# Third tile's attention by halves of the contraction, in its own two PSUM banks

## What was changed

- The third tile (number 2) is worked in halves of the contraction like the first two. Its sums lie in PSUM banks 6 and 7, its two input parts in a buffer of their own (`A3`, where weight piece 0 was).
- Its load (0.5 MB) is issued ahead of mask pieces 2 and 3 instead of behind weight piece 3, and without a wait. Mask pieces 2 and 3 get other places.
- On TensorE its first half of the contraction stands between `modulation(2)` and `modulation(3)` (output half 0) and behind the second tile's (output half 1). Its second half stands behind `modulation(4)`, `modulation(5)` and the fourth tile's transposes.
- `modulation(2)`, now into bank 4, waits for the third tile's first modulated half. `modulation(4)` and `(5)` go to bank 0 and wait until the first tile's sums are set aside. `modulation(6)` and `(7)` follow tile 4 instead of tile 2, `(8)` and `(9)` tile 6 instead of 5.
- ScalarE takes the square root of tile 5's variance ahead of tile 3's modulation. VectorE does tile 4's statistics ahead of setting tile 1 aside, and tile 5's behind the gate.

The diff, cut to what the text speaks of:

```diff
-    MP = [at(f"mask_piece_{i}", [C // 2, HALF], I32, kb) for i, kb in enumerate((96, 104, ST + 8, ST + 28))]
+    MP = [at(f"mask_piece_{i}", [C // 2, HALF], I32, kb) for i, kb in enumerate((96, 104, 112, 120))]
...
+    A3 = [at(f"attn_in_third_{n}", [C, P], F32R, kb) for n, kb in (("hi", 80), ("lo", 84))]
...
-    MOD_BANK, TURN_BANK, MASK_BANK = (0, 6, 6, 6, 6, 6), {0: 3, 1: 7, 3: 6, 4: 6}, 7
+    MOD_BANK, TURN_BANK, MASK_BANK = (0, 4, 0, 6, 6, 6), {0: 3, 1: 4, 3: 6, 4: 6}, 7
...
+    def attn_bank(t):
+        return 6 if t == 2 else 2 * (t % 2)
+
+    def hi_of(t):
+        return A3[0] if t == 2 else AH[t % 2]
+
+    def lo_of(t):
+        return A3[1] if t == 2 else AL[t % 2]
...
             load_weight(0)
+            load_x(2)
             load_mask(2)
             load_mask(3)
             load_weight(2)
...
             load_wmod(3)
             load_weight(1)
             load_weight(3)
-            sp.wait_ge(mask_step, MASK_STEPS + 2)
-            load_x(2)
             load_x(3)
             load_wmod(4)
...
-                if t >= 3:
+                if t > BY_HALVES:
...
                 else:
-                    act.wait_ge(half_low1, 4)
+                    act.wait_ge(half_low1, 2 * BY_HALVES)
                 modulate(4, HM[0], MODS[0], batch_of(t), modulated1, whole(t))
-                act.wait_ge(attn_done, t - 1)
+                act.wait_ge(attn_done, 1 if t == 4 else t - 1)
...
+            root(0, 2)
             act.wait_ge(mod_read, 2)
             half_input1(0, 0)
             half_input1(0, 1)
+            norm1(2)
+            half_input1(0, 2)
...
-            for t in range(TILES):
-                if t == 1:
-                    start1(3)
-                    input1(2)
-                    start1(4)
-                    input1(3)
-                    start1(5)
-                    root(1, 0)
-                    input1(4)
-                else:
-                    both = t - 2 >= HALF_TILES
-                    if both:
-                        input2(t - 2 - HALF_TILES)
-                    elif t > 4 and t + 1 < TILES:
-                        input1(t + 1)
-                    if t >= 1:
-                        root(1, t - 1)
-                    if both and t + 1 < TILES:
-                        input1(t + 1)
+            start1(3)
+            half_input1(1, 2)
+            start1(4)
+            root(0, 5)
+            input1(3)
+            norm1(5)
+            input1(4)
+            root(1, 0)
+            for t in range(2, TILES):
+                both = t - 2 >= HALF_TILES
+                if both:
+                    input2(t - 2 - HALF_TILES)
+                elif t > 4 and t + 1 < TILES:
+                    input1(t + 1)
+                root(1, t - 1)
+                if both and t + 1 < TILES:
+                    input1(t + 1)
...
+            ln1_sums(2)
             split_weight(0)
             half_low_part1(0, 0)
+            ln1_factors(2)
             sum_mask(2)
             half_low_part1(0, 1)
...
+            half_low_part1(0, 2)
             split_weight(2)
...
-            ln1(2)
             ln1(3)
             set_aside(0)
-            low_part1(2)
+            half_low_part1(1, 2)
+            ln1(4)
             set_aside(1)
             gate(0)
-            ln1(4)
             ln1(5)
             low_part1(3)
             residual_sum(0)
             residual_norm(0)
+            low_part1(4)
...
-                    if m == 2:
-                        pe.wait_ge(rows_read, 2)
+                    if m == 1:
+                        pe.wait_ge(half_modulated1, half_at(0, 2))
+                    elif m == 2:
+                        pe.wait_ge(gated, 1)
                     elif m == 3:
-                        pe.wait_ge(gate_step, 2)
+                        pe.wait_ge(gated, 3)
...
             def attend_half(t, hb):
                 if hb == 0:
                     pe.wait_ge(low1, whole(t))
-                    pe.wait_ge(gated, t - 1)
+                    if t == 4:
+                        pe.wait_ge(gate_step, 1)
+                    else:
+                        pe.wait_ge(gated, t - 1)
...
             attend_first(0, 0, 0)
             attend_first(1, 0, 0)
+            half_turn1(0, 2)
             sum_partitions(1)
             modulation(2)
+            attend_first(2, 0, 0)
             modulation(3)
             attend_first(0, 1, 0)
             turn_mod(1, 1)
             attend_first(1, 1, 0)
             half_turn1(1, 1)
+            attend_first(2, 1, 0)
             attend_first(0, 0, 1)
             attend_first(0, 1, 1)
+            half_turn1(1, 2)
             attend_first(1, 0, 1)
-            turn1(2)
             attend_first(1, 1, 1)
             modulation(4)
             modulation(5)
-            for t in range(2, TILES):
+            turn1(3)
+            attend_first(2, 0, 1)
+            attend_first(2, 1, 1)
+            for t in range(BY_HALVES, TILES):
                 if t + 1 < TILES:
                     turn1(t + 1)
                 attend_half(t, 0)
                 attend_half(t, 1)
-                if t in (4, 7):
-                    turn_mod(t // 3 + 2, t // 3 + 1)
-                for j in {2: (6, 7), 5: (8, 9), 8: (10, 11)}.get(t, ()):
+                if t in (5, 7):
+                    turn_mod(t // 2 + 1, t // 2)
+                for j in {4: (6, 7), 6: (8, 9), 8: (10, 11)}.get(t, ()):
                     modulation(j)
```

More of the change, by code:

```diff
@@ L277, in adaln_kernel, with half_turns, half_at @@
     out_made = sem("out_made")
-    MOD_BANK, TURN_BANK, MASK_BANK = (0, 6, 6, 6, 6, 6), {0: 3, 1: 7, 3: 6, 4: 6}, 7
+    MOD_BANK, TURN_BANK, MASK_BANK = (0, 4, 0, 6, 6, 6), {0: 3, 1: 4, 3: 6, 4: 6}, 7
+    TURN_FROM = {0: 0, 1: QUARTER, 3: 0, 4: 0}
+    BY_HALVES = 3
+    HALF_TURNS = [(0, 0), (1, 0), (0, 1), (0, 2), (1, 1), (1, 2)]
+    def half_turns(half, t):
+        return HALF_TURNS.index((half, t)) + 1
+    def half_at(half, t):
+        return BY_HALVES * half + t + 1
+    def attn_bank(t):
[4 more added lines that the diff above has]
+        return A3[1] if t == 2 else AL[t % 2]
     LN_STEPS, GATE_STEPS = 9, 5
@@ L295, in whole @@
     def whole(t):
-        return t - 1
+        return t - BY_HALVES + 1
     def place2(e):
@@ L533, in _ @@
             load_ga(TPB)
-            load_wmod(8)
             def load_normed(d):
@@ L556, in _ @@
                     sp.dma_start(xn2_d[rows_of(t), :], XN2[t % 2][:]).then_inc(xn2_stored[t % 2], 16)
-                if t == 1:
+                if t == 2:
+                    load_wmod(8)
                     load_wmod(9)
@@ L896, in norm1 @@
                 act.wait_ge(ln1_step, LN_STEPS * (t + 1))
-                if t >= 4:
+                if t >= BY_HALVES + 2:
                     act.wait_ge(turned1, whole(t - 2))
                 elif t >= 2:
-                    act.wait_ge(half_turned, 2 * (t - 1))
+                    act.wait_ge(half_turned, half_turns(1, t - 2))
                 act.activation(XN[t % 2][:], x_slot(t)[:], ACT.Identity, bias=NB[t % 2][:],
@@ L911, in half_input1 @@
             def half_input1(half, t):
-                e = 2 * half + t
                 cs = slice(HALF_C * half, HALF_C * (half + 1))
-                act.wait_ge(half_turned, 2 * t + half + 1)
+                act.wait_ge(half_turned, half_turns(half, t))
                 if t:
-                    act.wait_ge(half_low1, e)
+                    act.wait_ge(half_low1, half_at(half, t) - 1)
                 for c in range(HALF_C * half, HALF_C * (half + 1)):
@@ L921, in half_input1 @@
                 ins.then_inc(half_modulated1, 1)
-                act.wait_ge(half_modulated1, e + 1)
-                act.activation(AH[t][:, cs, :], HM[0][:, cs, :], ACT.Copy).then_inc(half_high1, 1)
+                act.wait_ge(half_modulated1, half_at(half, t))
+                if t == 2:
+                    act.wait_ge(w_lo, weight_at(0))
+                act.activation(hi_of(t)[:, cs, :], HM[0][:, cs, :], ACT.Copy).then_inc(half_high1, 1)
             def input1(t):
                 act.wait_ge(turned1, whole(t))
-                if t >= 3:
+                if t > BY_HALVES:
                     act.wait_ge(low1, whole(t - 1))
                 else:
-                    act.wait_ge(half_low1, 4)
+                    act.wait_ge(half_low1, 2 * BY_HALVES)
                 modulate(4, HM[0], MODS[0], batch_of(t), modulated1, whole(t))
-                act.wait_ge(attn_done, t - 1)
+                act.wait_ge(attn_done, 1 if t == 4 else t - 1)
                 act.activation(AH[t % 2][:], HM[0][:], ACT.Copy).then_inc(high1, 1)
@@ L1013, in _ @@
                     start1(t + 2)
-                if t in (2, 6):
-                    copy_rows(t // 4 + 3)
+                if t in (5, 7):
+                    copy_rows(t // 2 + 1)
                 if t in (2, 4, 7, 8):
@@ L1211, in read_mod @@
                 dve.wait_ge(mod_turned, 2 * ln + s + 1)
```

(39 more changed lines are left out.)

## The program it belongs to

```
mod = (silu(c) @ wmod).reshape(4, 6, 1, -1)
sa, ca, ga, sb, cb, gb = (mod[:, i] for i in range(6))
ga = (2 * (ga >= 0) - 1) * max(abs(ga), 0.25)      # gb likewise
h = layernorm(x) * (1 + ca) + sa                   # x: 4 x 512 x 1024, float32
x = x + ga * (h @ (weight * block_mask).T)         # weight 1024 x 1024, mask by 32 x 32 blocks of an int32 mask
h = layernorm(x) * (1 + cb) + sb
x = x + gb * ffn(h)                                # NF4 weights, 1024 -> 2752 -> 1024, gated with silu
```

## The kernel as it stood

| what | value |
|---|---|
| median time | 1569.68 us |
| profiled execution, its own time | 1569.33 us |
| its span | 1567.6 us |
| TensorE busy | 1539.4 us (98%) |
| VectorE busy | 1029.5 us (66%) |
| ScalarE busy | 989.6 us (63%) |
| TensorE in 0 to 16 us of the span | waits, first matmul at 15.87 us |
| TensorE busy in 49 to 57 us | 6.94 of 8.00 us |
| TensorE busy in 57 to 69 us | 11.98 of 12.00 us |
| TensorE busy in 69 to 130 us | 61.00 of 61.00 us |
| bytes moved in 16 to 69 us | 389 to 410 GB/s in every stretch |
| VectorE: gate's first step begins | 73.14 us |

### One profiled run, no edit

The page is one execution under the profiler, slowest core; times in us unless marked ns, Lnnn a source line. Parts: engine busy times, 40 slices in busy tenths (PEclk is TensorE's granted clock), DMA queues, the critical chain, the costliest instruction groups (busy, mean ns, idle before and its releaser), DMA issues.

```text
span 1567.6 us, 19154 instructions
## 1 busy us (share of the span) xinstructions
PE 1539.4 (98%) x7200; PEld 1269.6 (81%) x7200; DVE 1029.5 (66%) x1486; ACT 989.6 (63%) x1290; POOL 5.5 (0%) x10
## 2 busy tenths in 40 slices
PE   5899999999999999999999999999999999999999
PEld 3688888888888888888888888888888888888887
DVE  5687786555555455547676666666875757956994
ACT  3475676998888888884898988785433432333220
POOL 0000000000000000000000000000000000000000
PEclk9999999999999999999999999999999999999999
DMA  9976423564555445532778787786777868947973
GB/s 368 372 258 228 134 81 138 177 200 166 186 169 187 153 162 180 178 128 97 257 228 252 207 250 208 207 254 171 260 292 272 332 204 302 343 160 268 397 279 122
DMA packets 170139, 345.97 MB, mean 221 GB/s; under 512 B 14752, under 2 KB 65344, under 8 KB 170048
## 3 DMA queue, kind: packets, MB, share of 16 engines
q1 hardware_dynamic: 170048, 344.76, 65.1%
HBM read 249.77 MB, written 94.93 MB: 220 GB/s over the span
## 4 chain that ended last, share of the span: by engine, by line
PE 96%; DMA 2%; DVE 0%; ACT 0%; SPq 0%; issue 0%
PE ps L1916 10%; PE ps L1915 10%; PE ps L1914 10%; PE ps L1988 9%; PE ps L1987 9%; PE ps L1989 9%; PE ps L1925 9%; PE ps L1927 9%; PE ps L1926 9%; PE ps L1832 4%; PE ps L1834 4%; PE ps L1833 4%; DMA wmod<-wmod 2%; PE ps L1789 2%; PE ps L1772 1%; DVE attn_w_lo L1368 0%
## 5 line engine op out<-in xcount | busy, mean ns | idle before, releaser
L861 ACT ACTIVATE w_raw<-w_raw 128x1024 f32<-128x1024 f32 x287 | 304.6, 1061 | 9.1
L1914 PE MATMUL ps<-ffn_in_hi,w_hi 128*128 128x512 f32 x688 | 268.6, 390 | 0.0
L1916 PE MATMUL ps<-ffn_in_hi,w_lo 128*128 128x512 f32 x688 | 267.8, 389 | 0.0
L1915 PE MATMUL ps<-ffn_in_lo,w_hi 128*128 128x512 f32 x688 | 267.7, 389 | 0.0
L1987 PE MATMUL ps<-t_hi,s_hi 128*128 128x512 f32 x616 | 239.6, 389 | 0.0
L1988 PE MATMUL ps<-t_lo,s_hi 128*128 128x512 f32 x616 | 239.6, 389 | 0.0
L1989 PE MATMUL ps<-t_hi,s_lo 128*128 128x512 f32 x616 | 239.6, 389 | 0.0
L1925 PE MATMUL ps<-x_m_hi,stream_hi 128*128 128x512 f32 x604 | 235.0, 389 | 0.0
L1926 PE MATMUL ps<-x_m_lo,stream_hi 128*128 128x512 f32 x604 | 235.0, 389 | 0.0
L1927 PE MATMUL ps<-x_m_hi,stream_lo 128*128 128x512 f32 x604 | 235.0, 389 | 0.0
L1114 ACT ACTIVATE s_hi<-s_raw 128x1408 fp32r<-128x1408 f32 x56 | 77.4, 1383 | 241.2 <-DVE s_raw L1624 192.6
(11 more groups left out here) (136 smaller groups left out, 2078.1 us busy)
## 6 DMA issues: line engine op xcount, KB each, us to landing
s_raw<-h_d SPq DMA_DIRECT2D x96, 704.0 KB, 5.6
stream_raw<-t_d SPq DMA_DIRECT2D x150, 256.0 KB, 3.4
t_d<-combined SPq DMA_DIRECT2D x106, 256.0 KB, 2.6
wmod<-wmod SPq DMA_DIRECT2D x12, 2048.0 KB, 15.3
t_raw<-w_d SPq DMA_DIRECT2D x88, 256.0 KB, 6.1
w_codes<-w12q SPq DMA_DIRECT2D x41, 512.0 KB, 5.3
h_d<-h_tile SPq DMA_DIRECT2D x44, 256.0 KB, 2.4
h_d<-up_c SPq DMA_DIRECT2D x44, 256.0 KB, 3.3
```

What stands on the lines that cost most here:

```text
L861: act.activation(RAWF[r], RAWF[r] if j else RQ[r][:], ACT.Prelu, bias=bias, scale=sign, alpha=slope).then_inc(line_ready, 1)
L1914: pe.matmul(acc, RH[r][:, k, :], HH[:, b, k, :], start=(k == 0), stop=False)
L1915: pe.matmul(acc, RH[r][:, k, :], HL[:, b, k, :], start=False, stop=False)
L1916: last = pe.matmul(acc, RL[r][:, k, :], HH[:, b, k, :], start=False, stop=(k == C - 1))
```

## Timing with the edit

Run time went up by 0.86%.

The kernel got slower. It takes 1583.36 us (median of 6 runs, 1582.45 to 1584.3), against 1569.58 us before on the same chip (6 runs, 1569.29 to 1571.34). The ratio is 1.0086, with a 95% interval of 1.0073 to 1.0099. The profiled execution took 1583.53 us and its span is 1581.5 us, 13.9 us over the span before.

What follows compares the result with a forecast made beforehand. TensorE was taken to bound the kernel; 3.0 + 0.8 - 0.3 - 1.0 was given as a gain of about 2.5 to 3.3 us, from 1569.58 us before. Forecast: 1566.6 us, range 1564.2 to 1569.2 us.

Steps and rivals of the forecast that it cites:

- its holes before 57 us: TensorE's idle stretches of 0.75, 3.20 and 1.08 us: two waits for parts of wmod, one for a second-half input.
- any new hole: Idle time the change adds on TensorE, subtracted from the gain; forecast where tile 5's root precedes tile 3's modulation, about 1.2 us.
- The holes of 3.20 and 1.08 us: TensorE's idle stretches before 57 us; twelve matmuls of the third tile's first half, about 2.8 us, were to fill each.
- the loads come 1.3 us later: The third tile's 0.5 MB load, at about 400 GB/s ahead of both wmod parts, was to delay them by 1.3 us.
- VectorE's extra work and that wait: VectorE's added work ahead of the splits, and the third part's wait for the modulated half: about 0.3 us lost together.
- The low clock behind the 3.20 us hole: The part there takes 3.62 us, not 1.93 us; keeping 2.4 GHz would gain 1.7 us, given half, so 0.8 us.
- A new hole of about 1.2 us: TensorE may idle because ScalarE takes tile 5's root, needing statistics that follow the gate, before modulating tile 3.
- 8.9 us against 7.5 us of cover: Gate to variance, root, modulating, rounding and splitting, against TensorE's 1.0 us transposes, 5.5 us second half, 1.0 us transposes.
- That sum: The total gain forecast, 3.0 + 0.8 - 0.3 - 1.0, given as about 2.5 to 3.3 us.
- the clock's term: The gain if the shorter pause keeps TensorE at 2.4 GHz: 1.7 us, given half, so 0.8 us.
- The strongest way to the other side: Third tile's statistics queue ahead of the first two tiles' splits; holes before parts 2 and 3 grow some 3 us each.
- the early gain: Time TensorE saves before 57 us, from filled holes and perhaps a higher clock, expected to move the kernel's end.

## Looking back

### Why the prediction was wrong

**Main cause.** The forecast was 1566.6 us, in a range of 1564.2 to 1569.2 us; the kernel took 1583.36 us, against 1569.58 us before. The change moves `wmod` parts 6 and 7 behind tile 4, so parts 8 and 9 (4 MB), which reuse their buffers, can be loaded only then, and the change issues them right ahead of tile 3's 0.5 MB store. That store then landed after 12.9 us instead of 3.3 us; tile 7's input, which reuses the store's buffer, came that much later; and TensorE waited 13.15 us and then ran for 6.2 us at a granted clock of 0.51. Placing these two loads that late in the otherwise unchanged kernel made it 10.5 us slower. With one of the two behind the store the changed kernel's wait was 7.95 us, with both behind it 2.90 us. Loading them a tile apart, behind tile 3's and tile 4's stores, and copying the rows of parts 6 and 7 ahead of tile 7's norm brought the kernel from 13.8 us to 0.7 us above the kernel before.

The chip's side of this: all of these transfers are issued by SyncE, and the traces show the small store landing behind the large loads issued ahead of it, in 3.2, 9.7 and 12.9 us with 0, 2 and 4 MB of them. A 0.5 MB load issued right ahead of the 4 MB landed in 4.4 us, about as fast as without them (4.2 us). The Trainium skill says in "DMA: Bandwidth & Descriptors", section "Queues, rings and completion order", that SyncE and ScalarE each own one row of rings and that on each DMA engine the descriptors are consumed in ring order; the three landing times agree with that.

Point by point:

- *"TensorE bounds the kernel, and the end moves by what the change takes out of its holes before 57 us, less any new hole."* Right as a rule: TensorE's busy time stayed at 1540 us, and the 13.9 us are idle time and low clock. What failed is how it was used: see the step that failed below.
- *The holes of 3.20 and 1.08 us are filled, and the loads come 1.3 us later: 3.0 us of gain.* Right for the holes: both are gone. `wmod` part 2 landed at 41.3 us instead of 39.8, and the hole ahead of it grew by 0.8 us; the third tile's modulated half, for which it also waits now, was ready at about the same time. VectorE's extra work and that wait were put at 0.3 us; the second tile's first half alone waited 0.4 us longer for VectorE.
- *The low clock behind the 3.20 us hole goes with a chance of half, 1.7 us.* It went: part 3's 32 matmuls took 1.93 us instead of 3.62 us, and the granted clock from 45 to 49 us was 1.00 in the changed kernel's profile and in those of all five kernels made from it, against 0.57 in the kernel before.
- *A new hole of about 1.2 us where tile 3's modulation waits for tile 5's root.* Right in place: 1.13 us, at 82.9 us, and 0.32 us just ahead of it, so 1.45 us. The prediction's own terms, 8.9 us against 7.5 us of cover, give 1.4 us, and its sum then took only 1.0. That sum gave 2.5 us, while the forecast of 1566.6 us stands for 3.1 us. The lead read ahead of tile 4's attention was 2.5 us. That it equals the sum is partly luck, as the clock's term came in whole (1.7 us instead of 0.8), and the new hole and the delays took that back.
- *The step that failed: "any new hole" was looked for only up to tile 3's attention, where the moved matmuls and vector work act. The move of two loads from behind the gate's reload and tile 1 to behind tile 2 was given no term.* The two parts themselves are needed only after tile 6, and they did arrive in time. What was late was the small store behind them, whose buffer feeds tile 7: in the kernel before, tile 7's norm ended only 4.0 us ahead of its transposes, and 4 MB at about 400 GB/s are an estimated 10 us. A second change of order got no term either: ScalarE's copy of the rows of parts 6 and 7 now stood behind tile 7's norm. With tile 3's store on time again, TensorE still waited 2.8 to 2.9 us for that copy, and putting it ahead of the norm took 1.5 us off the time.
- *The strongest way to the other side: the third tile's inputs come late, 1573 us.* Wrong in place. The loss lies at 122 us and behind, not ahead of parts 2 and 3, where the one hole grew by 0.8 us and the other went.
- *That the early gain reaches the end time.* Not shown by any run. With the two loads a tile apart and the copy put first, the lead was 3.1 us ahead of tile 4's attention, 3.4 us of small waits behind it took it back, and the kernel was level with the one before (1570.99 against 1570.32 us). The largest, 1.8 us ahead of `wmod` part 10, hangs on the store of tile 6, which stands behind the loads of parts 10 and 11 in both kernels and landed after 15.0 us (12.3 us before). The kernel before met this place with 0.15 us to spare, so a lead has nothing to gain there until that store moves, and that was not tried.

### What to carry to other kernels

When a change moves a compute step, follow the buffers that it frees: the loads into them move too, and in a shared queue everything issued behind them moves with them. Ask of each moved load not only "is it there in time for its user?" but "which small store or reload now stands behind its bytes, and how much slack does that have?" Bytes divided by the measured rate give an estimate of the delay; here 4 MB at 400 GB/s are 10 us against 4.0 us of slack, and the store came 9.6 us late. And look for such a place further on too: a lead is lost where the kernel before already only just meets a late input. In engines that work in order, an input that comes late also holds what merely stands behind it, as the rows behind tile 7's statistics did.

### What the runs showed of the hardware

A small transfer behind large ones in the same queue landed late: a 0.5 MB store landed in 3.2 us with none ahead, 9.7 us with one 2 MB load, 12.9 and 13.3 us with two. Bytes issued behind a transfer hardly delayed it: a 0.5 MB load landed in 4.4 us with 4 MB issued right after it, and in 4.2 us in the kernel before.

The granted clock did not always fall where it had fallen before. The stretch from 26 to 33 us, behind a pause that is the same in both kernels (waits of 0.90 and 1.66 us), had 0.76 in the kernel before and 1.00 in the changed one, and its 32 filler matmuls took 5.47 and 3.84 us. This can't be put down to the change: of the five kernels made from the changed one four had 0.76 there, one of them after nearly the same waits (0.93 and 1.66 us), and one had 1.00 (after 0.52 and 1.66 us). The low stretch behind the long hole follows the hole: after the 13.15 us wait 0.51 over 6.2 us, while with 0.27 us of waiting at the same transposes the clock was 1.00 from 120 to 130 us.
